# Half-token norm and dense layers inside attention, fused down-product, and one-pass double norms

### What does this kernel compute?

```python
x = _layernorm(x)                       # before each sub-layer, without weights
# L2_attn: two layers of this form, then a last norm; L3_attn: one, with rotary q/k and relu
h = layernorm(x, ln1_g, ln1_b)
q, k, v = h @ wq + bq, h @ wk + bk, h @ wv + bv          # 16 heads of 32
x = x + softmax(mask(q @ k.T * 32 ** -0.5)) @ v @ wo + bo
h = layernorm(x, ln2_g, ln2_b)
x = x + gelu(h @ w1 + b1) @ w2 + b2                      # w1: 512 x 2048, w2: 2048 x 512
# L1_xattn: layernorm of the layernorm; L1_attn: rms norm (1e-6) of the layernorm
```

### What does the change do?

Half-token blocks and one-pass norms.

A norm of a norm becomes one norm whose variance term is `var * (1 + again) + eps * again`; where the once-normed tokens are needed too, a second factor gives them (`once`). Inside L2's and L3's attention the second norm and the up-product are done for halves of 256 tokens: the first half's turn and first products stand on PE before the last output tile. Between L2's two layers, and at L3's end, the down-product and the next norm (and, in L2, the next query and key products) share one block. `scores` of the last tile moves ahead of `turn_output`. Buffers and loads are arranged anew: the up-product's weights and the small vectors are loaded earlier, and L3's ring chunks 0 to 11 are loaded in the down-product's block, 12 to 19 after its last matmul (before: 0 to 7 in the second norm's block, 8 to 11 in the down-product's, 12 to 19 in the last norm's).

```diff
-def normalise(m, dst, src, eps, rms=False, dstT=None, ...
+def normalise(m, dst, src, eps, dstT=None, scale=None, bias=None, ahead=None, vectors=None, again=None, once=None):
...
+            if again is not None:
+                dve.tensor_scalar(m.den[:], m.mv[:, :, 1], 1.0 + again, eps * again, ALU.mult, ALU.add).then_inc(*ready.up())
...
+            if once is not None:
+                dve.wait_ge(*rooted.at(2))
+                for t in range(T):
+                    dve.tensor_scalar(once[:, t, :], src[:, t, :], m.mv[:, t, 0:1], m.rstd_once[:, t:t + 1],
+                                      ALU.subtract, ALU.mult)
...
+class HalfNorm:
...
+    def scaled(self, dve, half):
+        m = self.m
+        dve.wait_ge(*self.rooted.at(half + 1))
+        for t in (2 * half, 2 * half + 1):
+            dve.tensor_scalar(self.n[:, t, :], self.src[:, t, :], m.mv[:, t, 0:1], m.rstd2[:, t, 0:1],
+                              ALU.subtract, ALU.mult).then_inc(*self.normed.up())
...
+    def turn(self, pe, half):
...
+                ins = pe.transpose(m.ps[:, self.banks[c // 2], (c % 2) * 256 + i * P:(c % 2) * 256 + (i + 1) * P],
+                                   self.n[:, t, c * P:(c + 1) * P], m.ident[:])
...
+class HalfFeatures:
...
+    def product_of(self, pe, q):
...
+        for k in range(C):
+            if n == 0:
+                pe.wait_ge(*self.norm.taken.at(C * half + k + 1))
+            ins = pe.matmul(m.ps[:, self.banks[q % R], 0:256], w[:, k, mm * P:(mm + 1) * P],
+                            m.yT[:, k, 256 * half:256 * half + 256], start=(k == 0), stop=(k == C - 1))
+        ins.then_inc(*self.product.up())
...
+def tokens_then_features(m, dst, srcT, w, kchunks, brow, add, there, norm, outs=None, also=None, ahead=None,
+                         late=None):
...
+    EARLY = 4
...
+            start_loads(sp, ahead)
+            if late:
+                sp.wait_ge(*product.at(T))
+                start_loads(sp, late)
...
+            for t in range(T - 1):
+                tokens(t)
+            if kchunks > C:
+                norm.turn(pe, 0)
+                tokens(T - 1)
...
+                for q in range(EARLY):
+                    feats.product_of(pe, q)
...
+            norm.turn(pe, 1)
+            if feats:
+                for q in range(EARLY, 2 * feats.G):
+                    feats.product_of(pe, q)
...
 def attention(m, z, qT, kT, wv, wo, v_sent, out_sent, scale, vrow=None, orow=None, clip=None, bound=None, custom=False,
-              ahead=None, inside=None):
+              ahead=None, inside=None, norm=None, feats=None):
...
             for t in range(T - 1):
                 turn_probs(t + 1, 0)
+                if t + 3 < T:
+                    scores(t + 3)
                 turn_output(t)
                 turn_probs(t + 1, 1)
                 project(t)
-                if t + 3 < T:
-                    scores(t + 3)
                 attend(t + 1)
+            if feats:
+                norm.turn(pe, 0)
+                for q in range(2):
+                    feats.product_of(pe, q)
             turn_output(T - 1)
+            if feats:
+                feats.product_of(pe, 2)
             project(T - 1)
+            if feats:
+                for q in range(3, 6):
+                    feats.product_of(pe, q)
+                norm.turn(pe, 1)
+                for q in range(6, 2 * feats.G):
+                    feats.product_of(pe, q)
...
             def add(t):
                 dve.wait_ge(*product.at(t + 1))
                 dve.tensor_tensor(z[:, t, :], ps[:, 7, :], z[:, t, :], ALU.add).then_inc(*added.up())
+                if norm:
+                    dve.wait_ge(*added.at(t + 1))
+                    norm.moments(dve, step, t)
+                    if t % 2:
+                        norm.factors(dve, step, t // 2)
...
                 normalise_output(t)
+                if norm and t == 2:
+                    norm.scaled(dve, 0)
                 add(t)
+            if norm:
+                norm.scaled(dve, 1)
...
+        normalise(m, n, m.x, 1e-5, again=1e-5, once=z, dstT=m.yT, scale=cols[:, 0, 0, :], bias=cols[:, 0, 1, :], vectors=q_sent,
...
+        tokens_then_features(m, m.x, qkh, wb, 16, rows[:, 2, :], m.x, second_sent, HalfNorm(m, m.x, m.y, 1e-5), also=z,
+                             ahead=[chunks.load(i) for i in range(12)], late=[chunks.load(i) for i in range(12, RING)])
```

More of the change, by code:

```diff
@@ L367, in _, with __init__, moments, factors @@
                     dve.tensor_copy(dst[:, t, :], m.ps[:, t, :])
+class HalfNorm:
+    def __init__(self, m, src, n, eps, scale=None, bias=None, vectors=None, again=None, once=None, banks=(4, 5)):
+        self.m, self.src, self.n, self.eps, self.again, self.once = m, src, n, eps, again, once
+        self.scale, self.bias, self.banks = scale, bias, banks
+        self.vectors = vectors
+        self.ready, self.rooted, self.normed = m.sig("half_var_ready"), m.sig("half_rstd_ready"), m.sig("half_normed")
+        self.turned, self.taken = m.sig("half_turned"), m.sig("half_turned_taken")
+    def moments(self, dve, step, t):
+        step(dve.bn_stats(self.m.stats[:, t, :], self.src[:, t, :]))
+    def factors(self, dve, step, half):
+        m, pair = self.m, slice(2 * half, 2 * half + 2)
+        for t in (2 * half, 2 * half + 1):
+            ins = dve.bn_aggr(m.mv[:, t, :], m.stats[:, t, :])
+        step(ins)
+        if self.once is not None:
+            dve.tensor_scalar(m.den2[:, pair, 1], m.mv[:, pair, 1], self.eps, None, ALU.add)
+        if self.again is not None:
+            ins = dve.tensor_scalar(m.den2[:, pair, 0], m.mv[:, pair, 1], 1.0 + self.again, self.eps * self.again,
+                                    ALU.mult, ALU.add)
+        else:
+            ins = dve.tensor_scalar(m.den2[:, pair, 0], m.mv[:, pair, 1], self.eps, None, ALU.add)
+        ins.then_inc(*self.ready.up())
+    def roots(self, pool):
+        m = self.m
+        for half in range(2):
+            pool.wait_ge(*self.ready.at(half + 1))
+            if half:
+                pool.wait_ge(*self.rooted.at(half))
+            pool.tensor_tensor(m.rstd2[:, 2 * half:2 * half + 2, :].rearrange("p t i -> p (t i)"),
+                               m.den2[:, 2 * half:2 * half + 2, :].rearrange("p t i -> p (t i)"),
+                               m.minus_half[:], ALU.pow).then_inc(*self.rooted.up())
+    def scaled(self, dve, half):
+        m = self.m
+        dve.wait_ge(*self.rooted.at(half + 1))
+        for t in (2 * half, 2 * half + 1):
+            dve.tensor_scalar(self.n[:, t, :], self.src[:, t, :], m.mv[:, t, 0:1], m.rstd2[:, t, 0:1],
+                              ALU.subtract, ALU.mult).then_inc(*self.normed.up())
+    def scaled_once(self, dve):
+        m = self.m
+        if self.once is not None:
+            for t in range(T):
+                dve.tensor_scalar(self.once[:, t, :], self.src[:, t, :], m.mv[:, t, 0:1], m.rstd2[:, t, 1:2],
+                                  ALU.subtract, ALU.mult)
+    def turn(self, pe, half):
+        m = self.m
+        for c in range(C):
+            for i in range(2):
+                t = 2 * half + i
+                if c == 0:
+                    pe.wait_ge(*self.normed.at(t + 1))
+                ins = pe.transpose(m.ps[:, self.banks[c // 2], (c % 2) * 256 + i * P:(c % 2) * 256 + (i + 1) * P],
+                                   self.n[:, t, c * P:(c + 1) * P], m.ident[:])
+            if c % 2:
+                ins.then_inc(*self.turned.up())
+    def take(self, act, half):
+        m = self.m
+        if half == 0 and self.vectors:
+            act.wait_ge(self.vectors.sem, self.vectors.made)
+        for c in range(C):
+            if c % 2 == 0:
+                act.wait_ge(*self.turned.at(2 * half + c // 2 + 1))
+            act.activation(m.yT[:, c, 256 * half:256 * half + 256],
+                           m.ps[:, self.banks[c // 2], (c % 2) * 256:(c % 2) * 256 + 256], ACT.Identity,
+                           bias=0.0 if self.bias is None else self.bias[:, c:c + 1],
+                           scale=1.0 if self.scale is None else self.scale[:, c:c + 1]).then_inc(*self.taken.up())
@@ new lines, with __init__, on_act, take @@
+class HalfFeatures:
+    def __init__(self, m, outs, norm, banks, share=False):
+        self.m, self.outs, self.norm, self.banks = m, outs, norm, banks
+        self.work = [(o, mm) for o in range(len(outs)) for mm in range(outs[o][1].shape[2] // P)]
+        self.G = len(self.work)
+        self.share = share
+        self.product, self.taken_a, self.taken_v = m.sig("half_product"), m.sig("half_taken_act"), m.sig("half_taken_dve")
+    def on_act(self, q):
+        return not self.share or self.outs[self.work[q % self.G][0]][3] != ACT.Identity or q % 2 == 0
+    def product_of(self, pe, q):
+        m, R = self.m, len(self.banks)
+        half, n = divmod(q, self.G)
+        o, mm = self.work[n]
+        _, w, _, _, landed = self.outs[o]
+        if half == 0 and mm == 0:
```

(129 more changed lines are left out.)

138 lines of the change are left out of this document (79 added, 59 removed).

### What does the profiler show before the change?

One profiled execution on the slowest core, in us unless ns is written; L12 is line 12 of the kernel. 1 busy time (PEld: TensorE's weight loads), 2 busy tenths in 40 slices (PEclk: granted clock), 3 DMA queues, 4 the chain that ended last, 5 costly groups with the idle time before them and its releaser, 6 DMA issues. The chain is left out here.

```text
span 4029.5 us, 40893 instructions
## 1 busy us (share of the span) xinstructions
PE 3269.2 (81%) x16177; PEld 1457.0 (36%) x16177; DVE 1264.1 (31%) x2538; ACT 651.6 (16%) x1127; POOL 147.8 (4%) x153
## 2 busy tenths in 40 slices
PE   7997789975998865778777988698999788766666
PEld 3443443332444332334334444343444343111111
DVE  3554410003444358653523121311344421000000
ACT  2442111001332110010001111011344010100000
POOL 0000010000000022000000000000000100000000
PEclk9998899997999987898888999799999889988887
DMA  3100189983110201112133030377100233999998
GB/s 125 40 29 32 75 337 414 415 362 112 55 62 0 78 21 37 69 50 75 64 158 124 11 123 11 132 296 292 43 31 11 74 149 137 422 421 421 421 422 353
DMA packets 94499, 655.33 MB, mean 163 GB/s; under 512 B 18323, under 2 KB 19221, under 8 KB 30613
## 3 DMA queue, kind: packets, MB, share of 16 engines
q1 hardware_dynamic: 90196, 639.69, 39.3%
q0 software_dynamic: 4160, 13.63, 0.9%
HBM read 643.78 MB, written 9.50 MB: 162 GB/s over the span
## 5 line engine op out<-in xcount | busy, mean ns | idle before, releaser
L491 PE MATMUL banks<-wvb,ctxT 128*128 128x512 f32 x768 | 346.6, 596 | 0.0
L2329 PE MATMUL banks<-ring,h 128*32 128x512 f32 x1024 | 164.7, 749 | 85.6 <-DMA ring<-in_L_ffn_w 61.8
L487 PE MATMUL banks<-ctxT,wkb 128*128 128x512 f32 x512 | 230.9, 596 | 3.3 <-PEq L137 3.3
L2317 PE MATMUL banks<-ring,mine 128*32 128x512 f32 x1024 | 165.9, 697 | 58.6 <-DMA ring<-in_L_ffn_w 57.0
L491 PEld LDWEIGHTS banks<-wvb,ctxT 128*128 128x128 f32 x768 | 139.6, 191 | 162.2 <-issue 153.2
L1312 PE MATMUL banks<-ring,xT 128*64 128x512 f32 x736 | 167.1, 609 | 12.0 <-DMA ring<-in_L_ffn_Wg 5.5
L709 DVE COPY prT<-banks 128x512 f32<-128x512 f32 x160 | 109.6, 685 | 129.4 <-PE banks L561 127.9
L251 PE MATMUL banks<-identity,normed_tokens 128*128 128x128 f32 x160 | 43.1, 427 | 128.7 <-DVE normed_tokens L229 128.7
L2418 DVE COPY mine<-mT 128x32 f32<-128x32 f32 x31 | 5.6, 181 | 442.4 <-PE banks L2317 442.4
L609 ACT ACTIVATE pr<-pr,col 128x512 f32<-128x512 f32 x160 | 114.7, 717 | 119.9 <-DVE col L683 119.9
L487 PEld LDWEIGHTS banks<-ctxT,wkb 128*128 128x128 f32 x512 | 92.9, 191 | 110.8 <-issue 99.4
(11 more groups left out here) (535 smaller groups left out, 4519.3 us busy)
## 6 DMA issues: line engine op xcount, KB each, us to landing
ring<-in_L_ffn_w SPq DMA_DIRECT2D x256, 1024.0 KB, 26.7
ring<-in_L_ffn_Wd SPq DMA_DIRECT2D x24, 2048.0 KB, 24.8
ring<-in_L_ffn_Wg SPq DMA_DIRECT2D x23, 2048.0 KB, 17.8
ring<-in_L_ffn_Wu SPq DMA_DIRECT2D x23, 2048.0 KB, 19.7
wa<-in_L_ffn_W SPq DMA_DIRECT2D x32, 1024.0 KB, 12.2
wb<-in_L_ffn_W SPq DMA_DIRECT2D x32, 1024.0 KB, 10.0
ctxT<-in_ctxT SPq DMA_DIRECT2D x24, 1024.0 KB, 4.8
extra<-in_ctx SPq DMA_DIRECT2D x8, 1024.0 KB, 6.7
```

The source lines that it names most:

```text
L487: ins = pe.matmul(ps[:, u % 2, :], wkb[:, k, u * P:(u + 1) * P], (extraT if knorm else ctxT[:, par])[:, k, :], start=(k == 0), stop=(k == ...
L491: ins = pe.matmul(ps[:, u % 2, :], ctxT[:, par, k, r * P:(r + 1) * P], wvb[:, k, :], start=(k == 0), stop=(k == C - 1))
L2317: ins = pe.matmul(ps[B4 * q:B4 * q + B4, 0, :], mine[:, e % 2, k, :], w[:, q * 512:(q + 1) * 512], start=(k == 0), stop=(k == C - 1))
L2329: ins = pe.matmul(ps[B4 * q:B4 * q + B4, 2, :], h[:, Q * n + q, :], w[:, q * D:(q + 1) * D], start=(n == 0), stop=(n == Q - 1))
```

### How long did it take before?

| what | us or share |
|---|---|
| median of 3 runs (lowest to highest) | 4023.57 (4021.43 to 4033.47) |
| profiled execution, time | 4031.18 |
| profiled execution, span of the trace | 4029.5 |
| PE matmul busy | 3269.2 (81%) |
| DVE busy | 1264.1 (31%) |
| ACT busy | 651.6 (16%) |
| mean granted TensorE clock | 0.896 |
| DMA share of the chain that ended last | 12% |

### Faster or slower?

The edit saved 1.6% of the run time.

The changed kernel took 3961.69 us (median of 4 runs, 3958.76 to 3964.37) against 4028.44 us (4 runs) of the kernel before: ratio 0.9838, 95% interval 0.9824 to 0.9852, so 66.7 us less. 3962 us had been forecast.

The account below looks back on a forecast made before the run. PE sets the pace where the change acts, its gaps being norms between products; DMA queues are full at L3's end. 39 (attention layers and seam) + 23 (norms) - 1 = 61 us, giving 3962 us, range 3942 to 3988.

Parts of the forecast that it names:

- Ten us at each attention layer: Behind attention in L2's two layers and L3: other half's products fill PE's 11.4 us gap, less turns (about 2.5) and stall.
- Earlier scores fill PE's waits: Inside attention: early products and earlier scores fill PE's waits, where DVE's moments delay the last output tiles one or two us.
- Nine us at the seam: Between L2's first down-product and the next query product: the gap filled with the other token half's products, 9 us saved.
- 23 us for four second norms of 6.42 us each: Double norms: four second norms go, 25.7 us at most; 23 us taken because some weight loads have less cover.
- Nothing at L3's end: L3's end: the fused norm brings nothing, since ring loads fill the DMA queues from the last down-product.
- The 1 us that a turn ahead of the last down-product was to cost: L3's end: the turn put ahead of the last down-product delays the loads of chunks 12 to 19, costing 1 us.
- Slower, if half matmuls had to wait out their weight loads: Half matmuls: 896 unhidden weight loads of 0.19 us would add 170 us, about 4130 us; chance of slower 0.03.
- the forecast of streaming: Half matmuls of 256 columns were expected to stream, from one L784 matmul taking 0.11 us with 64-column weights.

### Why was the prediction right?

The change took the kernel from 4028.4 to 3961.7 us, 66.7 us, where 61 us and 3962 us against the 4023.6 us known then had been forecast. Main cause: before, PE stood still behind each of three attention layers while DVE and POOL did the norm of all four token tiles (a wait of 5.88 us, then 16 slow turns, the transposes of the normed tokens on PE: 11.4 us in all ahead of the up-product). With the norm and up-product put back as blocks of their own, these three stretches grew by 41.3 us and the kernel took 3994.6 us, 0.9927 of the kernel before where the changed one takes 0.9838. With the halves and the tile-wise moments kept but no product started before both halves were turned, the stretches were 23.8 us longer than in the changed kernel, and the kernel took 3982.4 us: the larger part of the gain is overlap of one half's norm with the other half's products. In all, the edited stretches lost 68.2 us in the traces: 38.5 behind attention, 19.4 in the double norms, 10.2 between L2's first down-product and the second layer's attention, and 0.1 at L3's end.

Point by point:

- *Ten us at each attention layer, 30 in all.* Right in mechanism, too small in size: the stretches shrank by 14.1, 13.8 and 10.6 us, 38.5 in all. The working behind the ten gives less than ten: a hole of 11.4 us, less 2.5 us for the turns that stay and a stall, is under 9, and the rest had no number. The turns that stay took 2.13 us and the stall 0.37, so that part was read well. What the sum left out is the clock outside the hole: in L2's first layer the last output projection took 3.60 us instead of 5.31 (granted clock 0.69 before, 1.00 after), and the up-product some 55.5 instead of 56.95 (0.82 over its first 10 us before, 1.00 after). Of the 14.1 us 8.2 are idle time of PE and 5.9 busy time. Waits of 1.8 us ahead of the last output tile went too.
- *Earlier scores fill PE's waits.* Wrong. With the last tile's scores put back behind the first output projection L2's stretches stayed at 115.6 and 115.8 us, and L3's shrank from 115.5 to 112.2 us, in a single run. L2's first projection did come 1.4 us sooner after the change, but it does so with the scores late as well (31.00 against 30.95 us from the attention's start). In L3 the scores wait 2.63 us in PE's queue for DVE, and what stands behind them waits with them; that is why L3 gained only 10.6. It was not the moments that DVE now computes inside attention: without them, with norm and up-product as blocks of their own, L3's stretch was still 3.4 us longer than before the change.
- *Nine us at the seam, from L2's first down-product to the second layer's attention.* Right: 10.2 us between the traces, 9.9 with down-product, norm and query and key product put back as blocks of their own.
- *23 us for four second norms of 6.42 us each.* About right: 22.2 us with the second passes put back (4.7, 4.5, 6.5, 6.6), 19.4 between the traces. In L1's two stages the full price is not reached, because, as forecast, loads had less cover there: after the change DVE's copies out of PSUM, behind the turns, wait 4.63 us in L1_xattn until the query weights land, where they waited 1.50 us for the turns before, and 1.55 us for a load in L1_attn. The rest between 22.2 and 19.4 is the clock: ahead of L2's attention the products ran at full clock from the first before the change, and 2 us longer both after it and with two passes.
- *Nothing at L3's end, because the loads of chunks 12 to 19 begin with the last down-product and fill the queues.* Right. The ring's refill began 82.0 us after the down-product's start before and after, 81.8 us with down-product and norm as blocks of their own, and from there the queues move 420 GB/s to the end. The 1 us that a turn ahead of the last down-product was to cost did not show. The joined block issues the write of the routing's result 3.5 us sooner, but the read that waits for it no sooner: in all seven traces the write lands 0.6 to 0.8 us after the last of these eight loads (3349.27 after 3348.60 us in the changed kernel), whenever it was issued. No run moved the loads by themselves.
- *Slower, if half matmuls had to wait out their weight loads.* It did not happen: 208 matmuls of 256 columns in 45.06 us, 0.217 us each, with a load of 0.190 us beside every one. A load waited out would have made 0.407 us. The row that the forecast of streaming rested on, 0.11 us for a matmul of 256 columns on 64-column weights, was not like for like: those matmuls start in pairs (at 2160.20 and 2160.21 us, the next pair at 2160.42), so a pair takes the 0.22 us that one half matmul takes on 128. The Trainium skill (TensorE: Matmul & The Clock Gate, part 3, Packing small matmuls) says in its list of what overlaps that a weight load overlaps a running matmul only when it goes to other rows of the array; by that rule, as an estimate, 896 loads of 0.190 us, 170 us, would have been added. These loads fill all 128 rows and overlap all the same, so the trace differs from that sentence here. The same section also lets a load into a background weight buffer run ahead of running matmuls, which agrees with the overlap; no run shows the buffer itself.

That the total came out within 1 us of the forecast is in part luck. The saving was 66.7 us where 61 had been forecast, and the start was taken as 4023.6 us for a kernel that took 4028.4 in the longer series; the two nearly cancel. Against the traces the sum has 8.5 us too little at the attention layers, 1.2 too little at the seam and 1.1 at the end, and 3.6 too much at the norms.

### What carries over to other kernels?

When a norm stands between two products, split the tokens so that one half's norm runs under the other half's products; count as the gain not only the hole but the slow clock around it (5.9 of 14.1 us in L2's first layer was shorter busy time). Ahead of a stage that DMA sets, look for the moment from which the queues are full, and don't polish what comes between. Moving an instruction earlier in an engine's queue is free only if what it waits for is there: otherwise it blocks what stands behind it, as the scores did in L3 (2.63 us).

### What did the runs show of the hardware that was not expected?

- The same norm and product began at different clocks in different runs: ahead of L2's attention 16 turns took 4.05 us and the product began at full clock in one trace; in two others the turns took 4.40 and 4.41 us and the 64 matmuls behind them 29.9 to 30.0 us instead of 27.7. The two others are the changed kernel and the changed kernel with the norms in two passes again. The waits ahead of the turns (12.27, 5.84, 12.27 us) do not order them. From this norm to attention five traces with the one-pass norm lie within 0.8 us (40.7 to 41.5 us), the two with two passes 2.5 us apart (45.34 and 47.88). A difference of 2 us at the start of a product, between two traces alone, is thus not to be read as an effect of an edit. The turns of the changed kernel, with granted clock 0.50, and the same turns of the kernel before, with 0.66 (windows: stretch, length, busy of PE, weight loads, DVE, ACT and POOL, granted clock, DMA share, GB/s):

```profile
2109.00:2114.60 5.60, 4.41 (x16) 3.18 (x16) 4.81 (x10) 1.56 (x2) 1.03 (x1) 0.50 0.31 129
```

```profile
2124.00:2129.40 5.40, 4.05 (x16) 2.99 (x17) 2.98 (x6) 1.45 (x2) 0.00 (x0) 0.66 0.54 200
```

- A short stage can run slower than before without the edit beside it being the cause. Behind L3's last norm the router's gate matmuls took 1.08 us before and 1.94 after the change, but 1.93 to 1.94 in all five variants too, also in the one with the down-product and this norm as blocks of their own. Its last turns took 1.97 us in the changed kernel and 1.09 in the variant with two-pass norms, whose L3 end is the same code. Why the gate is slower in all six was not tried.
